# A pipelined Mamba block: residual add and norm statistics in mid-slot, logarithms of the second tile a slot earlier, history copied by DMA

**Trace summary.** How to read it: one execution, slowest core, us unless ns; L and a number is a source line. 1 busy time by engine, 2 the same in 40 slices (tenths; PEclk the granted TensorE clock), 3 DMA queues, 4 the chain that set the end, 5 groups by cost and what they waited for, 6 DMA issues and landing times.

```text
span 2193.4 us, 24806 instructions
## 1 busy us (share of the span) xinstructions
PE 1699.3 (77%) x7460; PEld 815.7 (37%) x7460; DVE 1927.9 (88%) x2928; ACT 1510.6 (69%) x1894; POOL 726.5 (33%) x602
## 2 busy tenths in 40 slices
PE   6777788877887877787877887877887877778764
PEld 3333343433443433343433343443343433334222
DVE  4698899999899899999988989889999999998884
ACT  3687677677777677777667777677777677777650
POOL 4332324333223333233433233333233433232311
PEclk9888889888888888888988888888888888898766
DMA  4676676666666666667666666666666666667650
GB/s 116 170 181 161 157 179 163 172 166 158 160 178 166 162 174 156 164 169 176 171 168 151 163 162 175 162 167 156 162 168 177 173 173 153 167 161 183 167 147 15
DMA packets 92691, 353.58 MB, mean 161 GB/s; under 512 B 9387, under 2 KB 43898, under 8 KB 59408
## 3 DMA queue, kind: packets, MB, share of 16 engines
q1 hardware_dynamic: 89488, 349.90, 63.3%
q0 software_dynamic: 3072, 2.10, 0.5%
HBM read 307.14 MB, written 50.33 MB: 163 GB/s over the span
## 4 chain that ended last, share of the span: by engine, by line
DVE 48%; PE 23%; issue 10%; DMA 8%; ACT 8%; SPq 1%; POOL 1%; DVEq 0%; POOLq 0%; ACTq 0%
DVE g_ps L927 18%; DVE h L941 15%; PE pj L760 7%; DMA rt<-ln_rows 7%; DVE xc L886 5%; PE v_ps L624 4%; PE pj L702 3%; ACT dec L471 2%; PE pj L726 2%; PE y_ps L643 2%; PE pj L683 2%; DVE st L859 2%; ACT L588 1%; DVE dl L896 1%; DVE x L866 1%
## 5 line engine op out<-in xcount | busy, mean ns | idle before, releaser
L941 DVE SCALAR_TENSOR_TENSOR h<-xr,bs,g_ps 128x512 f32<-128x512 f32 x1024 | 719.9, 745 | 18.2
L471 ACT ACTIVATE dec<-v_ps 128x1024 f32<-128x1024 f32 x512 | 523.3, 1022 | 274.3 <-PE v_ps L624 273.9
L927 DVE TENSOR_TENSOR g_ps<-dec,h 128x1024 f32<-128x1024 f32 x512 | 657.8, 1285 | 33.2 <-ACT dec L475 7.8
L624 PE MATMUL v_ps<-rt,sel_v 72*128 72x512 bf16 x1024 | 355.4, 433 | 248.0 <-ACT dec L471 191.4
L475 ACT ACTIVATE dec<-dec 128x1024 f32<-128x1024 f32 x512 | 539.0, 1053 | 0.0
L643 PE MATMUL y_ps<-h,cw 128*32 128x512 f32 x2048 | 314.3, 689 | 173.5 <-DVE h L941 173.3
L624 PEld LDWEIGHTS v_ps<-rt,sel_v 72*128 72x128 bf16 x1024 | 67.9, 100 | 621.6 <-issue 509.7
L702 PE MATMUL pj<-w_eff,xc 128*128 128x512 f32 x512 | 247.1, 628 | 0.0
L371 POOL TENSOR_TENSOR ve<-mv,ln_eps 128x2 f32<-128x2 f32 x32 | 33.7, 1053 | 516.3 <-DVE mv L862 516.3
L886 DVE SCALAR_TENSOR_TENSOR xc<-xi,conv_w_sb,xc 128x256 f32<-128x256 f32 x384 | 188.4, 558 | 0.0
L396 POOL TENSOR_TENSOR dx<-xr_sb,d_rep 128x512 f32<-128x512 f32 x64 | 90.2, 1410 | 291.8 <-PE y_ps L643 291.0
(11 more groups left out here) (104 smaller groups left out, 2069.0 us busy)
## 6 DMA issues: line engine op xcount, KB each, us to landing
xr<-x_rows SPq DMA_DIRECT2D x256, 1024.0 KB, 7.2
ln_rows<-ln_parts SPq DMA_DIRECT2D x64, 384.0 KB, 8.0
rt<-ln_rows SPq DMA_DIRECT2D x256, 96.0 KB
x_rows<-xr_sb SPq DMA_DIRECT2D x64, 256.0 KB, 7.4
out<-e SPq DMA_DIRECT2D x64, 128.0 KB
w_in_sb<-in_w_in SPq DMA_DIRECT2D x1, 1024.0 KB, 4.8
xr<-in_w_xd_t SPq DMA_DIRECT2D x1, 1024.0 KB, 7.7
xr<-in_w_dt SPq DMA_DIRECT2D x1, 1024.0 KB, 10.1
```

The source lines that it names most:

```text
L471: act.activation(dec[:, p % DEC_RING, :, :], v_ps[:, :, :], ACT.Exp).then_inc(v_taken, 1)
L624: last = pe.matmul(v_ps[:, i, :], sel_v[:, :, :].rearrange("p n b -> p (n b)"), rt[:, s % RING, 2 * k + i, :], start=True, stop=True)
L927: dve.tensor_tensor(g_ps[:, :, :], dec[:, p % DEC_RING, :, :], h[:, s % HALF, 2 * k:2 * k + 2, :], ALU.mult)\
L941: dve.scalar_tensor_tensor(out=h[:, hf, q, :], in0=xr[:, s % RING, q, :], scalar=bs[:, n % 2, step, q:q + 1], in1=g_ps[:, q % 2, :], op0=A ...
```

**Old kernel.**

| what | value |
|---|---|
| time, median of 3 | 2191.33 us |
| the profiled execution | 2195.24 us, span 2193.4 us |
| TensorE matmul (PE) | 1699.3 us, 77% |
| VectorE (DVE) | 1927.9 us, 88% |
| ScalarE (ACT) | 1510.6 us, 69% |
| GpSimd (POOL) | 726.5 us, 33% |
| mean granted clock of TensorE | 0.851 |
| share of the 16 DMA engines of the hardware queue | 63.3% |
| the chain that ended last | DVE 48%, PE 23%, issue 10%, DMA 8%, ACT 8% |
| of it, DMA rt<-ln_rows | 7% |

**Computes.**

```python
h = one_hot(x) @ embedding                       # 64 x 128 tokens, 256 features
def mamba(u):                                    # u = layernorm(h)
    x_inner, z = split(u @ W_in)                 # 512 channels each
    xc = silu(conv_b + sum(pad(x_inner)[:, k:k+L] * conv_w[:, k] for k in range(4)))
    delta, B, C = split(xc @ W_xproj); delta = softplus(delta @ W_dt + b_dt)
    # step by step over L = 128, with 16 states a channel
    state = exp(delta * A) * state + B * xc      # A = -exp(A_log)
    y = sum(state * C) + xc * D
    return (y * silu(z)) @ W_out
h = h + mamba(layernorm(h))
h = h + fp6_quantize(layernorm(h)) @ fp6_quantize(weight).T + bias
```

**Patch.** On VectorE the residual add with the statistics of the second norm moves from the start of its slot to the middle, behind the first decay and two state updates. The logarithms of the second tile and their split move from offset -1 to -2, the store of the parts from 0 to -1. The last columns of the convolution window are carried to the next one by a DMA of SyncE instead of a GpSimd copy, and not behind the last window.

```diff
@@ sync
+            def keep_history(n):
+                sp.wait_ge(conv_done, DT * (n + 1))
+                sp.dma_start(xi[:, :, 0:HIST], xi[:, :, WT:WT + HIST]).then_inc(hist_kept, 16)
...
-                n = window_at(s, 0)
+                n = window_at(s, -1)
                 if n is not None:
                     store_ln(n, 1)
+                n = window_at(s, -10)
+                if n is not None:
+                    if n + 1 < W:
+                        keep_history(n)
@@ gpsimd
-            def keep_history(n):
-                pool.wait_ge(conv_done, DT * (n + 1))
-                pool.tensor_copy(xi[:, :, 0:HIST], xi[:, :, WT:WT + HIST]).then_inc(hist_kept, 1)
...
-                n = window_at(s, -10)
-                if n is not None:
-                    keep_history(n)
+                n = window_at(s, -2)
+                if n is not None:
+                    split_ln(n, 1)
                 n = window_at(s, 15)
                 if n is not None:
                     ln2(n)
-                n = window_at(s, -1)
-                if n is not None:
-                    split_ln(n, 1)
@@ scalar
-                    act.wait_ge(hist_kept, n)
+                    act.wait_ge(hist_kept, 16 * n)
...
-                n = window_at(s, -1)
+                n = window_at(s, -2)
                 if n is not None:
                     ln_delta(n, 1)
@@ vector
-                n = window_at(s, 15)
-                if n is not None:
-                    add_out(n)
                 n = window_at(s, 16)
                 if n is not None:
                     ln2_b(n)
...
                     spread_bc(n)
+                n = window_at(s, 15)
+                if n is not None:
+                    add_out(n)
                 n = window_at(s, 4)
                 if n is not None:
                     gate(n, 0)
```

**After the run.** New time over old: 0.9892, so faster.

The changed kernel takes 2168.26 us (median of four, 2165.37 to 2173.42) against 2192.93 us of the kernel before on the same chip: a ratio of 0.9892, 95% interval 0.9865 to 0.9920. It is faster, by 24.7 us, and the forecast range (2080 to 2155) does not hold it.

A forecast was written before the change was run, and what follows sets the result against it. VectorE, busy 88% of the span, was taken to bound the loop. From 2191 us, 89 us of covered add wait came off and 13 us at the gate went back on: 2115 us, range 2080 to 2155.

The forecast's parts named there:

- Logarithms, their split and the history copy are off VectorE's path: Work on ScalarE (busy 69%) and GpSimd (33%), claimed to lie off VectorE's path; no cost in time was forecast.
- The net of the moved add: Residual add on VectorE, moved behind one decay and two state updates: at most 89 us gained, 13 us given back.
- 89 us taken from a wait of 3.57 us a window for the projection: At VectorE's residual add: 2.78 us of ready work covers part of each 3.57 us wait, 32 times, at most 89 us.
- 13 given back at the gate: First gate behind the add may wait for TensorE, which loses slack: 0.4 us a window allowed, 13 us in all.
- TensorE's start of the projection does not move with the change: TensorE enters the projection's slot once VectorE finished the state two slots back; claimed not to move with the add.
- about 25: Wait left at VectorE's residual add: 32 x (3.57 - 2.78) us, the part the 2.78 us of moved work leaves uncovered.
- The earlier store of the logarithms: Should remove part of the waits for reloaded rows, 7% of the chain that ended last, helping TensorE catch up.
- the statistics would be ready in time: Second norm's statistics come half a slot before use; 2.78 us just fits GpSimd's 1.05 us add and a like-sized power.

**Why the prediction fell short.**

The forecast was 2115 us, with a range of 2080 to 2155; measured were 2168.26. The direction was right, the size was not.

- **Main cause: the change lets GpSimd's split of the second tile's logarithms run against VectorE's convolution taps and a decay.** Taps are VectorE's multiply-adds of the convolution, a decay its product of the state with the decay factor. The changed kernel with only a wait added, which holds the split until that slot's state is written, takes 2090.11 us instead of 2168.26 (0.9523 and 0.9892 of the kernel before). Taps fall from 219.1 to 189.6 us and decays from 678.6 to 651.9 us (188.4 and 657.8 in the kernel before).
- **The step that failed: "Logarithms, their split and the history copy are off VectorE's path", argued from ScalarE being busy 69% and GpSimd 33%.** VectorE shows no wait for them in the profile, yet they cost it time. Everything but the moved add, alone, takes 2242.54 us against 2199.41: 43 us slower where nothing was forecast, with VectorE's busy sum 51.1 us larger in the profile. The parts combine badly: the old history copy waited for the last tap and stood ahead of the place to which the split was moved. With the copy taken off GpSimd nothing held the split back any longer; with the copy put back the time is 2092.39 us.
- **How it costs.** Six taps take 2.43 us with no long GpSimd instruction beside them, 3.49 beside one GpSimd product, 4.75 beside a product and a subtraction; a decay takes 2.19 instead of 1.22 us beside a subtraction. These VectorE instructions read two tensors from SBUF; the state update, which reads one from SBUF and one from PSUM, takes 745 ns in all the kernels. The subtraction of 1.34 us adds 4.75 - 3.49 = 1.26 us to the taps, and no idle time. The Trainium skill, in "SBUF — State Buffer", section "Who interferes with whom", says that a VectorE instruction with two SBUF inputs contends with a GpSimd instruction that reads SBUF, and that contention on the ports the two share is an exclusive lock. The trace agrees, if the time for which an instruction is locked out stands in its own duration: the 1.26 us are nearly the whole subtraction.
- **The net of the moved add was right, in part by luck.** The forecast was 89 us taken from a wait of 3.57 us a window for the projection, less 13 given back at the gate (the product that waits for the state sums): 76 us. The moved add alone measured 2199.41 - 2120.61 = 78.8 us. But the wait at the add fell by 72.9 us and not 89 (114.3 to 41.4), the gate's wait fell from 7.9 to 4.8 us instead of rising, and what was given back, 14.3 us of VectorE's busy sum, was another collision: the split at its old place against the second norm's apply (25.8 to 43.4 us). Waits elsewhere, of which the forecast said nothing, fell by some 14 us. In the changed kernel the gate's wait rose to 13.9 us, by 6 and not 13.
- **That TensorE's start of the projection does not move with the change was wrong in the whole kernel.** The wait left at the add was 54.4 us and not about 25. The lengthened taps and decay lie ahead of the state for which TensorE waits, so it idled 4.9 instead of 3.1 us in the mean. Behind that the state sums and the first half of the projection ran at the granted clock of 0.50 (1.2 GHz) in the window looked at, and the stretch up to the projection's end took 10.84 instead of 10.11 us. With the split held back it takes 9.75 us. That the longer idle time causes the longer stretch is not shown: in the kernel with everything but the moved add, two stretches behind 5.52 us of idle time took 9.66 and 11.25 us, at granted clocks of 0.63 and 0.54. The Trainium skill, in "TensorE: Matmul & The Clock Gate", section "What's actually happening", has the gated clock as the default that activity releases; the fall behind the idle time and the rise during the projection agree with that.
- **The earlier store of the logarithms brought less than thought.** Waits of matmuls and weight loads for reloaded rows, 157.9 us before, are 126.9 after the change, but 122.3 with the add moved alone, which leaves the store where it was, and 147.2 with everything but the add. Moving the add explains most of that fall.
- **With the collision out, the rest of the change is worth some 30 us more than the add alone** (2090.11 against 2120.61 us), where the forecast gave it no number. The wait at the add falls from 41.4 to 7.9 us, while VectorE's busy sum stays (1942.2 and 1940.2). With the add moved alone the split lengthens the second norm's apply, behind the add; in the changed kernel with the split held back it lengthens the first norm's apply (48.7 us instead of 24.5), ahead of the add, where VectorE would have waited. TensorE's stretch is shorter as well, 9.75 us instead of 10.38. How the 30 us divide between the two was not measured.
- **That the statistics would be ready in time held**: VectorE waited 1.1 us in all for the deviation, before and after.

**What to carry to other kernels.**

Work on an engine that nobody waits for is not free: before it is moved, ask what the other engine does at that moment, and whether both read SBUF there. A wait that looks useless (a small copy behind the last tap) may be what keeps two engines apart; when it is removed, put an ordering wait in its place, so that the collision falls where the other engine would have waited. Here that took 78 us off the changed kernel (2168.26 to 2090.11). When a busy sum grows with the same count of instructions, compare mean durations group by group before looking at waits.

**What the runs showed of the hardware.**

- The collision does not show as a wait: VectorE's groups only grew longer (taps 558 to 639 ns in the mean, decays 1285 to 1325), with no idle time ahead of the taps, and the busy share rose from 88 to 91% for a gain of 1%.
- The blocked time falls on single instructions: of the six taps that took 4.75 us, the shortest took 0.48 us and the longest 1.52.
- The apply of the norm, an instruction with one tensor input from SBUF, also doubles beside the split: with the split held back, 1.58 us for two instead of 0.73, its sum 48.7 instead of 24.3 us.
- With the history by DMA the queues carried 16 thousand packets more (92691 to 109059). No cost of them is seen: 2090.11 us with them and the split held back, 2092.39 with the copy on GpSimd again. These two kernels also start the split at different points of the slot, so a small cost is not excluded.
